# A post-norm decoder layer: the FFN input's integers made on ScalarE in place of VectorE

### Which function is being tuned?

```python
x = _layernorm(x + rwkv_attention(x, ...))             # recurrence over time
x = _layernorm(x + cross_attention(x, ctx_1024, ...))  # 16 heads, 77 context rows
x = _layernorm(x + ffn(x, w_gate, w_up, w_down))

def _act_quant(x):
    scale = 127.0 / jnp.clip(jnp.max(jnp.abs(x), axis=-1, keepdims=True), 1e-05)
    return jnp.clip(jnp.round(x * scale), -128.0, 127.0) / scale

def _bitlinear(x, w):                                  # the weights have three levels
    return jnp.einsum('bsi,oi->bso', _act_quant(x), _weight_quant(w))

gate = jax.nn.silu(_bitlinear(x, w_gate)); up = _bitlinear(x, w_up)
return _bitlinear(gate * up, w_down)
```

### Which lines change?

The two VectorE operations that write `x_int` become two ScalarE activations (Identity, with `x_scale` as the scale per token and the magic number as bias). They stand in ScalarE's body behind `apply_rwkv` and ahead of `x2_integers`. VectorE's step for the scale also waits for the `x_int` of the batch before, which reads `x_scale`.

```diff
+            def x2_scaled(b, p):
+                act.wait_ge(amax_ready, 3 * b + 3)
+                wait(act, xqt_ready, b)
+                for j in range(J):
+                    last = sc.activation(x_int[:, j, :], x2[p][:, j, :], ACT.Identity, scale=x_scale[:, j:j + 1],
+                                         bias=magic_p[:, 0:1])
+                last.then_inc(xu_ready, 1)
+
             def x2_integers(b):
...
                 if s[2]: apply_rwkv(s[2][0], s[2][1])
+                if s[4]: x2_scaled(s[4][0], s[4][1])
                 if s[4]: x2_integers(s[4][0])
...
-                elif n == 2:
+                else:
                     dve.wait_ge(amax_ready, 3 * b + 2)
                     wait(dve, sil_ready, 4 * b)
+                    wait(dve, xu_ready, b)
...
-                else:
-                    dve.wait_ge(amax_ready, 3 * b + 3)
-                    wait(dve, xqt_ready, b)
-                    for j in range(J):
-                        last = v.tensor_scalar(x_int[:, j, :], x2[p][:, j, :], x_scale[:, j:j + 1], MAGIC_HALF, ALU.mult, ALU.add)
-                    last.then_inc(xu_ready, 1)
...
-                if s[4]: ffn_quantise(s[4][0], s[4][1], 3)
```

### What did one profiled run look like?

One profiled execution on the slowest core, in us unless ns is written; L12 is line 12 of the kernel. 1 busy time (PEld: TensorE's weight loads), 2 busy tenths in 40 slices (PEclk: granted clock), 3 DMA queues, 4 the chain that ended last, 5 costly groups with the idle time before them and its releaser, 6 DMA issues. The chain is left out here.

```text
span 1147.4 us, 21276 instructions
## 1 busy us (share of the span) xinstructions
PE 1010.2 (88%) x6434; PEld 749.6 (65%) x6466; DVE 961.8 (84%) x2345; ACT 890.4 (78%) x1654; POOL 632.7 (55%) x1145
## 2 busy tenths in 40 slices
PE   2548899999999999999999999999999999998774
PEld 2336676777776676677776676677776676676551
DVE  2785899998999999999999999998899999895543
ACT  4265788888888888888888888888888888886755
POOL 4364655555566655655565665555566665654300
PEclk7788999999999999999999999999999999998986
DMA  6001101111011111111001111111001111100000
GB/s 228 19 4 24 25 25 33 33 35 34 8 30 34 34 33 33 33 34 34 15 23 35 34 33 33 34 34 35 17 21 34 35 33 33 33 17 12 13 10 18
DMA packets 83109, 36.90 MB, mean 32 GB/s; under 512 B 54837, under 2 KB 82485, under 8 KB 82997
## 3 DMA queue, kind: packets, MB, share of 16 engines
q1 hardware_dynamic: 82997, 35.56, 11.6%
HBM read 24.62 MB, written 8.39 MB: 29 GB/s over the span
## 5 line engine op out<-in xcount | busy, mean ns | idle before, releaser
L500 POOL TENSOR_TENSOR veps<-mv,ln_eps 128x2 f32<-128x2 f32 x96 | 18.9, 197 | 266.1 <-DVE mv L1115 266.1
L945 PEld LDWEIGHTS pb<-v_blk,p_t 128*128 128x128 f32 (+1 forms) x1280 | 149.4, 193 | 9.7 <-ACT p_t L704 9.7
L945 PE MATMUL pb<-v_blk,p_t 128*128 128x51 f32 (+2 forms) x1280 | 152.7, 276 | 2.1 <-ACT p_t L704 2.1
L675 ACT ACTIVATE gate_silu<-pg,gate_scale 128x512 f32<-128x512 f32 x128 | 88.0, 687 | 57.4 <-PE pg L989 55.9
L704 ACT ACTIVATE p_t<-pb 128x512 f32<-128x512 f32 x160 | 90.8, 589 | 43.8 <-PE pb L925 25.4
L1300 DVE TENSOR_REDUCE m_pad<-pb 128x4 bf16<-128x308 f32 x256 | 114.3, 469 | 10.4 <-PE pb L900 10.3
L1237 DVE TENSOR_TENSOR hid<-gate_silu,pu 128x512 f32<-128x512 f32 x128 | 87.7, 685 | 24.6 <-PE pu L989 20.5
L615 ACT ACT_TABLE_LOAD x74 | 94.9, 1283 | 1.3
L1123 DVE SCALAR_TENSOR_TENSOR mix<-dx,vec,x_t 128x256 f32<-128x256 f32 x192 | 86.1, 508 | 5.7 <-POOL dx L557 5.7
L564 POOL TENSOR_TENSOR den_cur<-e_cur,bb 128x512 f32<-128x512 f32 x32 | 37.8, 1182 | 94.1 <-DVE bb L1179 94.0
L850 PE MATMUL pk<-mix,w_sb 128*128 128x256 f32 x256 | 71.8, 407 | 17.0 <-DVE mix L1123 8.8
(11 more groups left out here) (180 smaller groups left out, 2923.6 us busy)
## 6 DMA issues: line engine op xcount, KB each, us to landing
x_t<-xt SPq DMA_DIRECT2D x32, 256.0 KB, 2.8
x_tok<-x SPq DMA_DIRECT2D x32, 256.0 KB, 3.1
out<-outb SPq DMA_DIRECT2D x32, 256.0 KB, 3.4
ctx_t<-ctxt SPq DMA_DIRECT2D x32, 77.0 KB, 3.2
w_sb<-wts SPq DMA_DIRECT2D x8, 256.0 KB, 6.6
v_blk<-v_sb SPq DMA_DIRECT2D x128, 9.6 KB
hid<-wg SPq DMA_DIRECT2D x1, 1024.0 KB, 7.5
hid_int<-wu SPq DMA_DIRECT2D x1, 1024.0 KB, 9.7
```

The costliest lines, as they stand in the source:

```text
L675: sc.activation(gate_silu[:, u % 2, :], pg[:, :], ACT.Silu, scale=gate_scale[:, u // 2:u // 2 + 1]).then_inc(sil_ready, 1)
L945: last = mm(pb[j][:, c0:c0 + NHEAD[n] * VW], p_t[0:k, q, s, j * P:(j + 1) * P], v_blk[p][0:k, g, n, 0:NHEAD[n] * VW], start=q == 0 and s == 0,
```

### What were the times without the change?

| what | value |
|---|---|
| time, median of 3 runs | 1153.58 us (1147.87 to 1153.74) |
| span of the profiled execution | 1147.4 us |
| TensorE matmul (PE) busy | 1010.2 us, 88% |
| VectorE (DVE) busy | 961.8 us, 84% |
| ScalarE (ACT) busy | 890.4 us, 78% |
| GpSimd (POOL) busy | 632.7 us, 55% |

### What did the forecast say?

No engine is full; a loop through all of them sets the 32.2 us batch. 1.28 - 0.15 - 0.14 = 1.0 us times 32 batches, added to 1153.6, gives about 1185; predicted 1184 us, range 1170 to 1195.

### Faster or slower?

New time over old: 1.0288, so slower.

| | kernel before | changed kernel |
|---|---|---|
| median on the same chip | 1151.34 us (4 runs) | 1185.43 us (4 runs, 1183.39 to 1186.41) |
| ratio to before | 1 | 1.0288, 95% interval 1.0255 to 1.0321 |
| VectorE busy | 961.8 us, 84% | 945.8 us, 80% |
| ScalarE busy | 890.4 us, 78% | 919.0 us, 78% |
| one batch in steady state (from transposes of x_int to the next) | 603.32 to 635.52: 32.20 us | 621.13 to 654.39: 33.26 us |

The account below looks back on a forecast made before the run.

Parts of the forecast that it names:

- VectorE's saved time would not come back: VectorE, integers moved away: about 0.53 us saved a batch ends as a wait in front of the maxima.
- What two activations cost: ScalarE, two added activations of 128x256: 1.09 us together, like their twins, the LayerNorm pair.
- Where they would stand: ScalarE's order, behind the LayerNorm pair: run from about 603.5 to 604.6, so transposes start 1.28 us later.
- The first deduction: TensorE, its wait for rneg ahead of the x1 transposes: about 0.15 us a batch won back, rneg being early.
- The second deduction: In front of the fifth maximum, between score end 607.93 and VectorE's start 608.07: about 0.14 us a batch won back.
- the rest of the batch would be rigid: From the maxima's transpose through attention output and ScalarE's run to the next LayerNorm: all hangs on it, leaving 1.0 us delay.
- The other side: TensorE and ScalarE catch up in idle times, VectorE sets the loop: 0.53 us a batch gained, about 1137 us; chance 0.05.

### Why was the prediction right?

The main cause: two activations, 1.08 us, were put into ScalarE's order at a place from which TensorE's in-order work hangs. The transposes of the integers start 1.25 us later in a steady batch, and a batch takes 33.26 us in place of 32.20. The kernel went from 1151.34 to 1185.43 us, 34.1 more; in the traces 29.4 us of it lie in 28 steady batches, the rest in the start and the last passes. The forecast was 1184 us.

That the time came out within 1.5 us is in part luck. The forecast started from 1153.6 us, 2.2 above the median of the four runs, and its cost, 32 us, was 2 too small; its sum gives 1185.6 us, and 1184 was said without a reason for the difference. Its 1.0 us for each of 32 batches also had no term for the start and the end.

- **That VectorE's saved time would not come back** held. VectorE is 84% busy and looks like the engine to relieve. The change takes 0.53 us a batch from it, and it gets 1.32 us of idle time in front of the fifth of its maxima over the attention scores. With the integers' operations cut to two columns and nothing given to ScalarE, VectorE was 0.39 us a batch shorter, and only 0.22 us arrived (1144.98 against 1150.53 us).
- **What two activations cost** was read from their twins, the LayerNorm pair: 1.09 us, and 1.08 was measured. The Trainium skill, "ScalarE: Activation LUTs", section "What ACT_TABLE_LOAD costs", gives 186 ns + 0.833 ns per element, and about 93 ns for each per-partition operand, here scale and bias: an estimate of 585 ns for 256 columns. The trace agrees with its median of 586 ns.
- **Where they would stand** held: ScalarE reaches them 0.76 us after the scale is there, because the first LayerNorm of another batch is ahead of them. Predicted delay of the transposes 1.28 us, measured 1.25.
- **The first deduction was mis-sized.** The prediction won back 0.15 us ahead of the x1 transposes, where TensorE had waited for `rneg`, VectorE's next operation behind the integers, and said that ScalarE's wait before xq_t only moves along. The x1 transposes did catch up, even 0.31 us of the delay: they start 0.38 us after the transposes of the integers instead of 0.69. But the gate product then waits 0.29 us for xq_t, and ScalarE's wait ahead of xq_t grows from 0.21 to 0.49 us. `xq_t` starts 0.43 us behind the start of its transposes before and 0.44 in the change, so this step does not get shorter, and it is now the one that ends last. Only 0.09 us is kept: from the transposes of the integers to the gate product it is 1.41 us instead of 1.50.
- **The second deduction**, the slack ahead of the fifth maximum, was taken as 0.14 us and is 0.10: from the start of the score to the start of its maximum it is 0.44 us before and 0.34 after. The sum is 1.25 - 0.09 - 0.10 = 1.06 us a batch, against 1.28 - 0.15 - 0.14 = 1.0 predicted.
- **That the rest of the batch would be rigid** held. The delay at the fifth maximum, 1.05 us, is still 1.05 us at the maxima's transpose, and the idle times behind it hardly move (before the copy of o_t 1.00 and 1.01 us). The other side, that TensorE and ScalarE would catch up in their idle times, did not happen: the waits behind the fifth maximum, of the two engines for each other inside the same loop, hardly changed their length.

It is the place, not the load. Two spare activations of the same size, with VectorE still making the integers, cost 12.5 us (1163.01 against 1150.53) behind the LayerNorm, where xq_t has to wait for them. In ScalarE's idle time before its copy of o_t they cost 3.8 us (1154.33), and nothing in a steady batch (32.21 us). With the integers on ScalarE ahead of the LayerNorm instead of behind it, the kernel took 1171.00 us: their transposes are only 0.53 us late there, but the LayerNorm's x1 transposes are late by 0.82 and the gate product by 0.86 us.

The Trainium skill, "Perfetto Trace Analysis", section "Optimizing Scalar/DVE Operations", says that moving work from VectorE to ScalarE may make sense if VectorE is saturated. Here it had 84% of the span and only short waits in the pass, and the move cost 3%: ScalarE's order, not its busy share of 78%, decided.

### What carries over to other kernels?

Before work is moved to a less busy engine, find the place in that engine's order and ask which results behind it another in-order engine waits for. An idle time is free only where the wait that ends it does not itself depend on the delayed work. Price such a change by one pass of the timelines, engine after engine, from the first delayed result to the next place with slack, and count each deduction only once the next wait on the path has been checked too.

### What was not expected of the hardware?

Most followed from the timelines. The exception is the end of the program. From 300 to 1000 us the granted clock rounds to 1.00 of full speed in every trace, but in the last passes it is lower, and not the same from kernel to kernel. These are the three passes from the fourth-last `xq_t` to the last, one trace for each kernel:

| kernel | three last passes | granted clock in them |
|---|---|---|
| integers' operations cut to two columns, nothing on ScalarE | 93.3 us | 0.93 |
| two spare activations behind the LayerNorm | 96.9 us | 0.92 |
| kernel before | 98.8 us | 0.89 |
| the change | 101.3 us | 0.87 |
| two spare activations in ScalarE's idle time | 101.5 us | 0.86 |
| integers on ScalarE ahead of the LayerNorm | 106.2 us | 0.83 |

The lower the clock, the longer the passes. The same two spare activations stand in a row that is shorter than the kernel before and in one that is longer. So it is not shown that they are the reason for the 3.8 us that they cost in ScalarE's idle time. These are single traces, and which is cause and which effect was not tested.
